# The first batches of a fused layer stage: order of the loads, banks of X, place of batch 1's X, first soft plus, slots of the weight split

**Profile.** The page is one execution under the profiler, slowest core; times in us unless marked ns, Lnnn a source line. Parts: engine busy times, 40 slices in busy tenths (PEclk is TensorE's granted clock), DMA queues, the critical chain, the costliest instruction groups (busy, mean ns, idle before and its releaser), DMA issues. The chain is left out here.

```text
span 3462.3 us, 56467 instructions
## 1 busy us (share of the span) xinstructions
PE 3040.1 (88%) x17449; PEld 2673.8 (77%) x17449; DVE 2842.7 (82%) x3290; ACT 2362.6 (68%) x4689; POOL 1940.4 (56%) x1180
## 2 busy tenths in 40 slices
PE   2545557899999999999999999999999987599998
PEld 2534445698989888898989899898988877577776
DVE  8913789989899999999999999999999952177776
ACT  5615879888887978888887978788897720033332
POOL 0013577766766776776767676676768530024334
PEclk9766779899999999999999999999999999899999
DMA  1231762466666666666666666666666577611111
GB/s 39 62 94 63 257 232 79 157 213 241 223 223 238 238 229 217 244 220 235 231 228 240 225 239 222 228 219 237 238 222 249 203 262 280 230 39 56 61 50 56
DMA packets 234495, 650.48 MB, mean 188 GB/s; under 512 B 18784, under 2 KB 110176, under 8 KB 233568
## 3 DMA queue, kind: packets, MB, share of 16 engines
q1 hardware_dynamic: 234208, 646.98, 53.2%
HBM read 590.03 MB, written 56.89 MB: 187 GB/s over the span
## 5 line engine op out<-in xcount | busy, mean ns | idle before, releaser
L832 POOL TENSOR_TENSOR la_y<-la_y,la_z 128x1024 f32<-128x1024 f32 x512 | 1242.7, 2430 | 747.1 <-DVE la_z L1224 739.4
L1214 DVE TENSOR_TENSOR_SCAN la_ps_d<-la_da,la_ps_d 128x1024 f32<-128x1024 f32 x512 | 1170.0, 2285 | 72.1 <-PE la_ps_d L1423 32.3
L981 ACT ACTIVATE la_da<-la_dt,la_a 128x255 f32<-128x255 f32 x2048 | 869.9, 502 | 1.4 <-DVE la_ps_d L1214 0.8
L971 ACT ACTIVATE la_dts<-la_dtx_t,la_bc_tok 128x512 f32<-128x512 f32 x1024 | 682.9, 720 | 61.1 <-PE la_ps_d L1423 52.4
L1423 PE MATMUL la_ps_d<-la_ident,la_dts 128*128 128x128 f32 x4096 | 555.1, 280 | 120.2 <-DVE la_z L1224 92.3
L1224 DVE TENSOR_TENSOR la_z<-la_ps_d,la_c_all 128x1024 f32<-128x1024 f32 x512 | 622.7, 1216 | 18.0 <-POOL la_y L832 0.3
L1423 PEld LDWEIGHTS la_ps_d<-la_ident,la_dts 128*128 128x128 f32 x4096 | 487.4, 145 | 188.2 <-issue 105.3
L1447 PE MATMUL la_ps_p<-la_u_t,la_ring 128*128 128x256 f32 x2048 | 514.6, 402 | 36.9 <-DVE la_t L1252 30.4
L1438 PE MATMUL la_ps_q<-la_e_hi,la_x_hi 128*128 128x384 f32 x2048 | 486.6, 359 | 41.6 <-DMA la_e_lo<-wlo_scratch 31.6
L1447 PEld LDWEIGHTS la_ps_p<-la_u_t,la_ring 128*128 128x128 f32 x2048 | 404.3, 204 | 92.8 <-issue 40.3
L1240 DVE SCALAR_TENSOR_TENSOR la_qkv<-la_ps_q,la_wl,la_qkv 128x384 f32<-128x384 f32 x480 | 289.3, 603 | 194.1 <-PE la_ps_q L1438 192.8
(11 more groups left out here) (258 smaller groups left out, 3501.0 us busy)
## 6 DMA issues: line engine op xcount, KB each, us to landing
la_e_hi<-whi_scratch SPq DMA_DIRECT2D x256, 768.0 KB, 4.3
la_e_lo<-wlo_scratch SPq DMA_DIRECT2D x256, 768.0 KB, 5.9
la_ring<-in_w_in SPq DMA_DIRECT2D x128, 512.0 KB, 4.2
la_c_all<-c_scratch SPq DMA_DIRECT2D x128, 256.0 KB, 4.8
la_ring<-in_w_out SPq DMA_DIRECT2D x64, 512.0 KB, 5.7
la_qkv<-in_w_qkv SPq DMA_DIRECT2D x32, 384.0 KB, 4.4
whi_scratch<-la_e_hi SPq DMA_DIRECT2D x32, 384.0 KB, 2.3
wlo_scratch<-la_e_lo SPq DMA_DIRECT2D x32, 384.0 KB, 3.3
```

The source lines that it names most:

```text
L832: G.tensor_tensor(y[:, ch], y[:, ch], z[:, s % 2], ALU.add).then_inc(y_added, 1)
L971: A.activation(dts[:, t % 2, j], dtx_t[:, j, half * HP:(half + 1) * HP], ACT.Copy, scale=bc_tok[:, slot, j, n:n + 1]).then_inc(dts_ready, 1)
L981: A.activation(da[:, t % DA_SLOTS, i, 1:T], dt[:, slot, c, 1:T], ACT.Exp, scale=a_w[:, c, n:n + 1])\
L1214: V.tensor_tensor_scan(ps_d[:, s % 2], da[:, s % DA_SLOTS].rearrange("p i t -> p (i t)"), ps_d[:, s % 2], 0.0, ALU.mult, ALU.add).then_inc ...
```

**Timings so far.**

| | before |
|---|---|
| time, median of 3 (lowest to highest) | 3465.69 us (3460.61 to 3471.36) |
| the profiled execution | 3464.02 us, span 3462.3 us, mean granted clock 0.946 |
| busy, TensorE / VectorE / ScalarE / GpSimd | 3040.1 (88%) / 2842.7 (82%) / 2362.6 (68%) / 1940.4 (56%) us |
| layer stage begins (first load issued) | 189.5 us |
| first scan of batch 0 / of batch 1 | 323.6 us / 519.1 us |

**Computes.**

```python
u = x * rsqrt(mean(x * x)) * norm_w            # after a layer norm of h
xz = u @ W_in.T; xc, z = split(xz, 2)
conv = depthwise_conv(xc, conv_w, taps=4) + conv_b
xs = silu(conv)
dBC = xs @ W_x.T                               # dt_lr (128), B (16), C (16)
dt = softplus(dt_lr @ W_dt.T + b_dt)
h_t = exp(dt * A) * h_(t-1) + dt * B * xs;  y_t = (h_t * C).sum()    # scan over 256 tokens
out = (y + xs * D) * silu(z) @ W_out.T + x
...
q, k, v = mixtures of 16 experts of LN(h) with weights w (routing)   # three matmuls of split values
```

**Modification.**

- The sync engine loads batch 0's input and its first three X weight pieces before the small tensors. The similarity and gate preparation moves from ahead of iteration -2 to its step 15.
- X of batches 0 and 1 alternates between two PSUM banks.
- The turns of the normalized input and X of batch 1 move from iteration -1 (steps 18 to 30) to steps 0 to 3 of iteration 0.
- Batch 0's soft plus and dtx run on VectorE, whole (128x2048), instead of eight half pieces on GpSimd.
- The weight split has four raw slots (two of them in `yg`); halves 0 to 7 are split in iterations -2 and -1, the other 24 are spread over the 32 steps of iteration 0.

```diff
+    SPLIT_EARLY = ((19, 21, 23, 25), (0, 2, 4, 8))
...
+        split_steps = ([(-2, s) for s in SPLIT_EARLY[0]] + [(-1, s) for s in SPLIT_EARLY[1]])
+        late = 2 * E - len(split_steps)
+        split_steps += [(0, i * STEPS // late) for i in range(late)]
...
         def raw(h):
+
+            if h % 4 < 2:
+                return yg[:].rearrange("p i t -> p (i t)")[:, h % 4 * KH * W3:(h % 4 + 1) * KH * W3]
             return qkv[:, h % 2].rearrange("p j n -> p (j n)")
...
+            load_hin(0)
+            for k in range(3):
+                load_x(0, k)
             load_first = (("norm_w", norm_w), ("conv_w", conv_w), ("conv_b", conv_b), ("b_dt", b_dt), ("a", a_w), ("d", d_w),
...
+            for h in range(4):
+                load_raw(h)
...
+                    if first(b, 0) and s == 1:
+                        place_u(1, 1, 0)
+                        place_u(1, 1, 1)
+                    if first(b, 0) and s in (2, 3):
+                        place_x(1, 2 * s - 4)
+                        place_x(1, 2 * s - 3)
...
+            def first_steps():
+
+                whole = [v.rearrange("p i t -> p (i t)") for v in (dt[:, 0], t1[:], log1p[:], t2[:], xs[:])]
+                step, exponential, log, rest, x = whole
+                dve.wait_ge(soft_one, 1)
+                V.tensor_tensor(step, exponential, step, ALU.subtract).then_inc(soft_corr, 2)
+                dve.wait_ge(soft_log, 1)
+                dve.wait_ge(soft_corr, 2)
+                V.tensor_tensor(step, step, log, ALU.add).then_inc(soft_corr, 2)
+                dve.wait_ge(soft_corr, 4)
+                V.tensor_tensor(step, rest, step, ALU.add).then_inc(dt_ready, 2)
+                dve.wait_ge(dt_ready, 2)
+                V.tensor_tensor(rest, step, x, ALU.mult).then_inc(dtx_ready, 2)
...
+                        if first(b, 0) and s == 2 + i // 2:
+                            convolve(1, i, 0)
+                            convolve(1, i, 1)
+                    for h in splits_at(b, s):
+                        low(h)
...
                     if i == 0:
                         pe.wait_ge(u_emptied, 2 * (m + 1))
-                    else:
+                    elif not two_banks:
                         pe.wait_ge(conv_step, CONV_OPS * m + CONV_OPS // 4 * i)
-                last = fill_in(ring[:, (8 + i) % RING], slot, t)
+                    elif i > 1:
+                        pe.wait_ge(conv_step, CONV_OPS * m + CONV_OPS // 4 * (i - 1))
+                last = fill_in(ring[:, (8 + i) % RING], i % 2 if two_banks else 0, slot, t)
...
+                        if first(b, 0) and s == 0:
+                            fill_u(1, f)
+                    for t in range(DI):
+                        if first(b, 0) and s == 1 + t // 4:
+                            fill_x(1, 1, t)
```

More of the change, by code:

```diff
@@ L490, in layer_stage @@
         qw_loaded = [sem(f"la_qw_loaded{k}") for k in range(2)]
-        raw_loaded = [sem(f"la_raw_loaded{k}") for k in range(2)]
+        raw_loaded = [sem(f"la_raw_loaded{k}") for k in range(4)]
         split_hi = sem("la_split_hi")
@@ L609, in layer_stage, with splits_at, first @@
         assert sum(PER_STEP[DT_AT[0]:DT_AT[1] + 1]) == 1 and PER_STEP[AFTER_DT[1]] == 1 and not PER_STEP[FX_AT]
+        split_steps = ([(-2, s) for s in SPLIT_EARLY[0]] + [(-1, s) for s in SPLIT_EARLY[1]])
+        late = 2 * E - len(split_steps)
+        split_steps += [(0, i * STEPS // late) for i in range(late)]
+        def splits_at(b, s):
+            return [h for h in range(2 * E) if split_steps[h] == (b, s)] if isinstance(b, int) else []
+        def first(b, n):
+            return isinstance(b, int) and b == n
         def raw(h):
+            if h % 4 < 2:
+                return yg[:].rearrange("p i t -> p (i t)")[:, h % 4 * KH * W3:(h % 4 + 1) * KH * W3]
             return qkv[:, h % 2].rearrange("p j n -> p (j n)")
@@ L698, in load_raw @@
             def load_raw(h):
-                after(sp, split_lo, h - 1)
-                sp.dma_start(raw(h), io["w_qkv"][:, h * KH * W3:(h + 1) * KH * W3]).then_inc(raw_loaded[h % 2], 16)
+                after(sp, split_lo, h - 3)
+                sp.dma_start(raw(h), io["w_qkv"][:, h * KH * W3:(h + 1) * KH * W3]).then_inc(raw_loaded[h % 4], 16)
             def store_split(h):
@@ L709, in body @@
                 for s in range(STEPS):
[L710 to L713, removed]
+                    for h in splits_at(b, s):
+                        store_split(h)
+                        if h + 4 < 2 * E:
+                            load_raw(h + 4)
                     if s == 0 and real(b):
@@ L717, in body @@
                         load_c(b, slot, s // (2 * BG) + 1)
-                    if s == 6 and real(b + 2):
+                    if s == 6 and real(b + 2) and not first(b, -2):
                         load_hin(b + 2)
@@ L748, in body @@
                     for k in range(3):
-                        if s == Z_AT[2 * k + 3] + 1 and real(b + 2):
+                        if s == Z_AT[2 * k + 3] + 1 and real(b + 2) and not first(b, -2):
                             if real(b):
@@ L756, in body @@
                         load_res(b)
-                    if s == X_AT[0] + 2 and real(b + 2):
+                    if first(b, 0) and s == 1:
+                        sp.wait_ge(x_filled, 5)
+                        load_x(1, 3)
+                    if s == X_AT[0] + 2 and real(b + 2) and not first(b, -1):
                         sp.wait_ge(x_filled, 4 * (b + 2) + 1)
@@ L838, in gate_y @@
                 after(pool, xn_filled, TJ * b)
+                if first(b, 0):
+                    pool.wait_ge(split_lo, 2 * E - 2)
                 G.tensor_tensor(yg[:, ch], y[:, ch], gate[:, ch], ALU.mult).then_inc(gated, 1)
@@ L922, in body @@
                 for s in range(STEPS):
+                    if first(b, -2) and s == NORM_AT + 2:
+                        pool.wait_ge(small, 16 * SMALL)
+                        pool.wait_ge(sim_step, 2)
+                        G.tensor_tensor(sim_rn[:], sim_rn[:], minus_half[:], ALU.pow).then_inc(sim_norm, 1)
                     if s == 0 and real(b - 1):
@@ L1104, in high @@
             def high(h):
-                act.wait_ge(raw_loaded[h % 2], 16 * (h // 2 + 1))
+                act.wait_ge(raw_loaded[h % 4], 16 * (h // 4 + 1))
                 if h >= 4:
@@ L1111, in body @@
                 for s in range(STEPS):
+                    if first(b, -2) and s == NORM_AT + 2:
+                        act.wait_ge(small, 16 * SMALL)
+                        A.activation(gates[:], gates[:], ACT.Exp, scale=-1.0).then_inc(gate_step, 1)
+                        act.wait_ge(sim_step, 3)
+                        A.activation(sim_hi[:], sim_sq[:], ACT.Copy).then_inc(sim_norm, 1)
+                    if first(b, 0) and s == 1:
+                        place_u(1, 1, 0)
[3 more added lines that the diff above has]
+                        place_x(1, 2 * s - 3)
                     if s == SILU_AT and real(b + 1):
@@ L1129, in body @@
                     for f in range(2):
-                        if s == U_AT[f] + 1 and real(b + 2):
+                        if s == U_AT[f] + 1 and real(b + 2) and not first(b, -1):
                             place_u(b + 2, slot, f)
@@ L1139, in body @@
                     for i in range(4):
-                        if s == X_AT[i] + 2 and real(b + 2):
+                        if s == X_AT[i] + 2 and real(b + 2) and not first(b, -1):
                             place_x(b + 2, i)
@@ L1167, in body @@
                         place_weights(b - 1, 1 - slot)
-                    if isinstance(b, int) and b == 0:
-                        high(s)
+                    for h in splits_at(b, s):
+                        high(h)
             iterations(act, body)
@@ L1175, in _, with similarity @@
             V = nc.vector
-            dve.wait_ge(small, 16 * SMALL)
             dve.wait_ge(consts, 11)
[L1178 to L1189, removed]
+            def similarity():
+                dve.wait_ge(small, 16 * SMALL)
+                V.tensor_tensor(sim_sq[:], sim[:], sim[:], ALU.mult).then_inc(sim_step, 1)
+                dve.wait_ge(sim_summed, 1)
+                V.tensor_scalar(sim_rn[:], ps_q[:, 0, 0:E], 1e-24, None, ALU.max).then_inc(sim_step, 1)
+                dve.wait_ge(sim_norm, 1)
+                V.tensor_tensor(sim_sq[:], sim[:], sim_rn[:].unsqueeze(1).broadcast_to([P, KC, E]),
+                                ALU.mult).then_inc(sim_step, 1)
+                dve.wait_ge(sim_norm, 2)
+                V.tensor_tensor(sim_lo[:], sim_sq[:], sim_hi[:].bitcast(F32), ALU.subtract).then_inc(sim_step, 1)
+                dve.wait_ge(gate_step, 1)
+                V.tensor_scalar(gates[:], gates[:], 1.0, None, ALU.add).then_inc(gate_step, 1)
+                dve.wait_ge(gate_step, 2)
+                V.reciprocal(gates[:], gates[:]).then_inc(gate_step, 1)
             def moments(m):
@@ L1243, in convolve @@
```

(44 more changed lines are left out.)

26 lines of the change are left out of this document (9 added, 17 removed).

**Effect.** The edit saved 1.3% of the run time.

The kernel after takes 3414.32 us, the median of four runs (3410.03 to 3419.75), against 3463.67 us for the kernel before (also four, 3460.61 to 3471.36): ratio 0.9865, interval 0.9847 to 0.9883, 49 us less. The profiled execution took 3410.03 us, its span is 3408.3 us (before 3462.3 us), the mean granted clock 0.955 (before 0.946). The two profiled executions are thus 54.0 us apart, the medians 49 us: each trace is a single execution, and some us of a difference between two traces are chance.

What follows compares the result with a forecast made beforehand. A serial chain bounds the kernel up to the first scan, VectorE in iteration 0. The terms sum to 13 + 26 + 3 - 12 + 13 = 43 us, so 3423 us, between 3403 and 3443.

Steps and rivals of the forecast that it cites:

- Two banks: Batch 0's X on TensorE: three convolution waits removed (10.4 us) and up to 8 us from running through; 13 us in all.
- The late weight piece: Batch 0's X: its fourth weight piece now queues behind split traffic; no separate size given.
- The part of the clock: Batch 0's X on TensorE: pieces taking 6.39 us after a gap take 3.69 us at best, up to 8 us more.
- dtx and first turn: Batch 0 before its first scan: dtx on VectorE ends 9 us earlier; without batch 1's X ahead, first turn 26 us earlier.
- Loads: Start of the layer stage: the input's earlier load gives about 3 us, the similarity chain still standing ahead of the turns.
- Given back: Iteration 0, four steps: batch 1's X costs TensorE 15 to 26 us, scans wait for drives 3 and 4, about 12 us.
- Early splits: Iteration 0: eight splits move into idle time, some 1.7 us each, 13 us gained.
- 6.1 us a step: Iteration 0: 195.5 us for 32 steps, 6.1 us each.
- The strongest way to the other side: Early split traffic delays X weights, batch 1's X stalls scans at the slow rate, freed time turns idle; ends at 3480 us.

**Why the prediction was right, and where its terms were off.**

The forecast was 3423 us, between 3403 and 3443 us; the median is 3414.3 us. The direction and the place of the terms were right: a serial chain up to batch 0's first scan, shortened, with a part given back in iteration 0, and nothing changed behind. The forecast gain was 43 us; 49 us were measured, and 44.8 us stand in the two traces at batch 1's first scan. One step named the wrong wait, and one term was more than twice too large; both are told below.

**Main cause.** Two parts together: batch 1's X no longer stands ahead of batch 0's chain in TensorE's program, and X goes through two PSUM banks. These two alone, with the four raw slots, made the kernel 0.9928 times as long (0.9912 to 0.9945), 3437.71 us, with batch 1's first scan 28.1 of the 44.8 us ahead. Before, the first turn of batch 0's dtx came at 310.55 us, though dtx was ready at 293.90 us, as batch 1's X stood ahead of it. After, dtx is ready at 267.30 us and the turn starts at 267.40 us. With batch 1's X put back in iteration -1, through one bank, and the rest kept, dtx was ready at 268.66 us, the turn came at 299.90 us, the first scan 34.4 us later, and the kernel took 3434.11 us instead of 3414.32 us. But the move alone, with one bank, made the kernel 1.0018 times as long (1.0003 to 1.0033): iteration 0 rose from 191.9 to 215.4 us, since VectorE has batch 1's convolutions ahead of the scans in its program and waited 14.4 us in them for pieces of X that the one bank held back. With one bank for both batches and all else of the change kept, the kernel took 3448.85 us. What the banks give without the move was not run.

**Two banks, forecast 13 us.** Between the start of batch 0's X and the end of its convolution the traces show 39.4 us before and 22.7 us after, 16.8 us less. The forecast took away three waits of 3.48 us, 10.4 us, allowed up to 8 us for pieces that run faster, and took something off for a fourth weight piece that queues behind split traffic. The waits fell to 0, 0.90 and 2.18 us, 7.4 us less, and TensorE's busy time fell from 25.65 to 16.24 us, 9.4 us less. The late weight piece came true: it was issued at 221.00 us and landed 5.8 us later, when the fourth piece started; without early splits it was issued at 217.54 us, and nothing waited. The part of the clock is the least firm. With one bank put back for both batches, the 64 matmuls of batch 0's X kept TensorE busy 22.62 us at a granted clock of 0.71, with two banks 16.24 us at 0.91. Both clocks lie between the two levels of 1.2 and 2.4 GHz. But two kernels with one bank and equal waits of 3.48 us took 25.46 us at 0.65 (the kernel before) and 18.52 us at 0.87 (the one with only batch 1's X moved), so that of the 9.4 us some 7 us can differ from one execution to another; what decides it is open. The Trainium skill, "TensorE: Matmul & The Clock Gate", section "What's actually happening", says that the clock is gated to 1.2 GHz by default and activity releases it; the same 16 matmuls took 3.69 us at a granted clock of 1.00 and 6.39 us at 0.59 here, which agrees. The Trainium skill, "Perfetto Trace Analysis", section "Matmuls", advises that independent groups rotate through banks so that emptying one overlaps the next group; these two kernels show that too, with waits of 4.35 us for the convolution that fall to 0 and 0.90 us, and to 2.18 us where the weight piece was late.

**dtx and first turn, forecast 26 us.** From the end of the convolution to the first scan the lead grew from 18.4 to 45.0 us, 26.6 us. Its parts: 9 us for soft plus and dtx on VectorE (four operations of 2.29 us for eight of GpSimd, 4.62 to 4.67 us a pair) and the rest for the place of batch 1's X. With soft plus back on GpSimd alone the first scan came 9.6 us later and the kernel took 3427.44 us. The Trainium skill, "GPSIMD Engine Reference", section "Engine selection", gives GpSimd about half of VectorE's speed for elementwise work on two inputs; 4.62 us for the same two halves against 2.29 us agree. The forecast did not say that the 9 us exist only because batch 1's X is gone: with X back, dtx on VectorE was ready as early, and waited 31 us.

**Loads, forecast 3 us.** X of batch 0 starts 1.6 us earlier. The input is normalized 8 us earlier (200.2 against 208.2 us), but the small tensors, behind 2 MB of input and weights, now let the similarity chain start at 201.83 us instead of 195.68 us, and TensorE waits for the end of that chain (4.16 us). This part was read from the traces and not run by itself.

**Given back, forecast 12 us.** This is the step that failed in its mechanism. The forecast had the scans wait for drives that stand behind batch 1's X on TensorE. From the first to the sixth scan the lead does fall by 11.0 us, but none of these scans after the first waits for a drive: the fourth, for one, starts 4.4 us after its drive has ended. What they stand behind is VectorE's own work. The forecast itself had VectorE as the limit of iteration 0 and put the convolution of batch 1, which moves there with X, at nothing; it takes 9.5 us of VectorE. VectorE's waits for ScalarE, which has pieces of X to wait for, grow by 2.4 us, and one split of 0.9 us is gone: 11.0 us. That the forecast came near them is luck. With batch 1's X back in iteration -1 iteration 0 is 11.8 us shorter. With one bank and only the move, 28 us were given back (22.8 us ahead at the first scan, 5.5 us behind at the sixth): the same convolution, and 14.4 us in which VectorE waits between its pieces.

**Early splits, forecast 13 us.** This is the term that was mis-sized. With all splits in iteration 0 and four raw slots kept, iteration 0 took 7.7 us more, 0.96 us a split, which is little more than VectorE's 0.95 us, not 1.7 us; and ahead of the first scan the early splits cost 2.7 us: the third piece of X waited 0.90 us and the fourth, for its late weight piece, 2.18 us. Net they give 5.0 us. Yet after the sixth scan the kernel after wins 10.8 us back. Some 4 to 5 us of that come without early splits: the kernel with all splits late wins back 3.8 us there, the one with only the move of X 4.8 us, that with the move and two banks 4.4 us. All three have four raw slots, and ScalarE's waits for raw halves from the sixth scan on, 3.6 us in the kernel before, are gone in them. That the slots are the cause was not isolated. The forecast's 6.1 us a step also counted 33 scans as 32; it was 6.0 us.

**The strongest way to the other side**, batch 1's X stalling the scans for its whole length at the slow rate, was named and came in part, but in another kernel: with one bank and only the move the time was 3467.5 us, with two of the four pieces near the slow rate (6.28 and 5.96 us) and two at 3.69 us. In the kernel after, the two banks keep it off.

Stage by stage the forecast was 3 + 13 + 26 - 12 + 13 = 43 us, and the traces show 1.6 + 16.8 + 26.6 - 11.0 + 10.8 = 44.8 us. So near a sum is partly luck: the splits gave 5 us and not 13, and some 4 us for which there was no term came in their place. The rest of the 49 us lies behind batch 1's first scan, where the forecast expected nothing, and was not followed. Nor do the single parts add up: the four that were undone one at a time cost 73 us together at batch 1's first scan, out of 44.8 us.

**What to carry to other kernels.**

In the prologue of a software pipeline, look for work of a later batch that stands in program order ahead of the first batch's chain, on an engine that has room later; and before it is moved, ask what in its new place stands behind it, on every engine that takes part. Here TensorE's pieces of X brought their convolutions along, which VectorE, the limit of the new place, has ahead of its scans. With one bank it waited inside them and the move gained nothing; with two banks only their own 9.5 us were left, and the move paid. When several parts sit on one chain, undo them one at a time and also do the largest alone. And where a profile puts a wait down to an engine, look when that engine was done: the fourth piece of X seemed to wait for a convolution that had ended 2.6 us before, and it was a late load.

**What the runs showed of the hardware that was not expected.**

The same split operation of VectorE takes 0.95 us at its least and up to 3.03 us in the kernel before. One of the long ones, and GpSimd's operation that runs at its start, from the kernel before:

```profile
437.40 2.97 DVE L1358 TENSOR_TENSOR la_e_lo<-la_qkv,la_e_hi 128x768 fp32r<-128x768 f32 x1 [0.28 <-ACT la_e_hi L1108]
```

```profile
437.20 2.36 POOL L832 TENSOR_TENSOR la_y<-la_y,la_z 128x1024 f32<-128x1024 f32 x1 [1.39 <-DVE la_z L1224]
```

GpSimd ends at 439.56 us, VectorE at 440.37 us, 0.81 us later: as if VectorE, which started 0.2 us behind, had done its work only then. The other order, a split that starts first, in the same kernel:

```profile
335.68 0.95 DVE L1358 TENSOR_TENSOR la_e_lo<-la_qkv,la_e_hi 128x768 fp32r<-128x768 f32 x1
```

```profile
335.84 3.00 POOL L832 TENSOR_TENSOR la_y<-la_y,la_z 128x1024 f32<-128x1024 f32 x1 [4.36 <-DVE la_z L1224]
```

Now the split takes its 0.95 us, and GpSimd 3.00 us instead of 2.36 us. All 32 splits in iteration 0 of the kernel before follow this. The 12 that start while GpSimd's operation runs end 0.80 to 0.86 us after it, whatever their own length (0.96 to 3.03 us); the other 20 take 0.95 or 0.96 us, and the 17 operations of GpSimd that start during one of them take 2.99 to 3.01 us, where the other 15 take 2.35 to 2.38 us but for one. The traces of the other seven kernels show the same within 0.1 us. No run here took the overlap away. The Trainium skill, "SBUF — State Buffer", section "SBUF: two separate sides", describes it so: VectorE, for an operation with two SBUF inputs, and GpSimd take a shared pair of ports as an exclusive lock for the whole instruction. These rows agree, in both orders. Over iteration 0 of the kernel before the 32 splits take 40.7 us of VectorE where 32 of the shortest would be 30.4 us.
